# Step 0 of a top-p attention search: one row maximum between two masks, two exponentials and logits ahead of the kept pair

### What is the reference?

```python
def _adj_from_feats(Xa, W1, W2, W3):
    logits = (Xa @ W1) @ W2 @ (Xa @ W3).T / TAU           # 2048 x 2048
    idx = argsort(-logits); vals = take(logits, idx)
    k_i = sum(cumsum(softmax(vals)) < 0.9, axis=1) + 1     # top-p per row
    masked = where(rank < k_i, logits, -inf)
    return softmax(masked, axis=1)

for s in range(2):
    A = _adj_from_feats(Xa, W1, W2, W3)
    Xf = Rf @ Xf; Xb = Rb @ Xb; Xa = A @ Xa
    Z = Z + (Xf @ U1[s] + Xb @ U2[s] + Xa @ U3[s])
```

### What was edited?

In step 0, in the groups that have a group after them, the row maximum of tile T+5 was taken after the second probe round, ahead of both masks of the second pair. It now stands between those two masks. For the kept pairs that begin with tiles 2 and 6, the exponentials of tile u+8 (10 and 14) and the logits of tile u+9 (11 and 15) were issued inside the pair's work; both now stand ahead of it, on ScalarE and on TensorE.

```diff
+        def ahead_of_kept(u):
+            return u > 0 and u % G4 == 2 and u + 2 * G4 < NT
...
# ScalarE
                     pu_copy(j)
...
+                if ahead_of_kept(u):
+                    exps(u + 2 * G4)
                 if u >= 0:
                     kept_columns(u, 0, 2)
                 if j < NT:
                     p_columns(j + 1)
                 if u >= 0:
                     kept_columns(u, 2, 4)
-                    if u + 2 * G4 < NT:
+                    if u + 2 * G4 < NT and not ahead_of_kept(u):
                         exps(u + 2 * G4)
...
# VectorE
-            def keep_pair(s, k):
+            def keep_pair(s, k, between=None):
...
                     mask(t, main)
+                    if between and t == T:
+                        between()
...
-                            keep_pair(s, k + h)
+                            keep_pair(s, k + h, (lambda: row_max(T + G4 + 1)) if h == 1 and more else None)
...
-                            if n == half * h + 1 and more:
+                            if n == half * h + 1 and more and (s == 1 or h == 1):
                                 row_max(T + G4 + 2 * h + 1)
...
# TensorE
                     p_u(j)
+                if ahead_of_kept(u):
+                    logits(u + 2 * G4 + 1)
                 if u >= 0:
                     transpose_kept(u, 0, 2)
...
                 if u >= 0:
-                    if u + 2 * G4 + 1 < NT:
+                    if u + 2 * G4 + 1 < NT and not ahead_of_kept(u):
                         logits(u + 2 * G4 + 1)
                     ax(u, NT // 2, NT)
```

### What did one profiled run look like?

How to read it: one execution, slowest core, us unless ns; L and a number is a source line. 1 busy time by engine, 2 the same in 40 slices (tenths; PEclk the granted TensorE clock), 3 DMA queues, 4 the chain that set the end, 5 groups by cost and what they waited for, 6 DMA issues and landing times.

```text
span 1534.3 us, 13659 instructions
## 1 busy us (share of the span) xinstructions
PE 1158.2 (75%) x4532; PEld 812.7 (53%) x4532; DVE 1222.1 (80%) x1946; ACT 560.6 (37%) x1244; POOL 241.3 (16%) x149
## 2 busy tenths in 40 slices
PE   3788898499683989991598669840980559999998
PEld 2455677377562745440355334520650447888887
DVE  2699877887796079998899989998999891777774
ACT  3454444245121256950466555640110133211110
POOL 0000010110110010221011002100110440544430
PEclk9988999799896999996699879975995789999999
DMA  5022210111100010220001000100020000122211
GB/s 165 1 96 103 76 64 30 58 59 50 59 11 4 11 58 1 89 82 34 1 35 69 35 1 35 69 35 0 28 83 0 26 1 0 59 93 92 86 71 38
DMA packets 22598, 73.22 MB, mean 48 GB/s; under 512 B 2896, under 2 KB 11024, under 8 KB 16368
## 3 DMA queue, kind: packets, MB, share of 16 engines
q1 hardware_dynamic: 16192, 60.86, 11.3%
q10 hardware_dynamic: 4608, 6.29, 1.1%
q0 software_dynamic: 1712, 5.12, 1.0%
HBM read 63.87 MB, written 8.39 MB: 47 GB/s over the span
## 4 chain that ended last, share of the span: by engine, by line
DVE 55%; PE 33%; issue 5%; ACT 4%; DVEq 1%; POOL 1%; DMA 1%; ACTq 0%; POOLq 0%
PE pM L1359 28%; DVE junk L862 16%; DVE low L904 5%; DVE top L906 5%; DVE low L960 3%; DVE nmax L840 3%; PE pL L1359 3%; PE pM L1469 2%; DVE low L944 2%; DVE em L969 1%; DVE em L933 1%; ACT ew L502 1%; DVE low L958 1%; DVE stats L801 1%; DVE junk L962 1%
## 5 line engine op out<-in xcount | busy, mean ns | idle before, releaser
L1469 PE MATMUL pM<-ident,em 128*128 128x128 f32 x448 | 67.4, 300 | 251.6 <-DVE dinv L1153 250.6
L1359 PE MATMUL pM<-g,adjb 128*128 128x512 f32 x512 | 222.9, 592 | 0.5 <-ACT g L592 0.5
L560 ACT ACTIVATE emt<-pM 128x512 f32<-128x512 f32 x128 | 70.6, 596 | 390.8 <-PE pM L1469 390.8
L862 DVE SCALAR_TENSOR_TENSOR junk<-ew,cur 128x2048 uint8<-128x2048 f32 x88 | 203.3, 2365 | 3.7 <-issue 2.9
L1469 PEld LDWEIGHTS pM<-ident,em 128*128 128x128 f32 x448 | 58.5, 155 | 267.7 <-DVE dinv L1153 258.4
L1359 PEld LDWEIGHTS pM<-g,adjb 128*128 128x128 f32 x512 | 97.2, 190 | 117.6 <-issue 115.8
L1359 PE MATMUL pM<-r,emt 128*128 128x256 f32 x512 | 129.8, 410 | 8.2 <-ACT emt L560 8.2
L1359 PE MATMUL pM<-xc,adjb 128*128 128x257 f32 x512 | 123.3, 396 | 7.4 <-ACT ew L502 5.1
L1359 PE MATMUL pM<-xc,emt 128*128 128x256 f32 x512 | 124.6, 398 | 3.4 <-ACT emt L560 2.4
L1359 PEld LDWEIGHTS pM<-r,emt 128*128 128x128 f32 x512 | 104.0, 207 | 31.6 <-issue 9.8
L1359 PEld LDWEIGHTS pM<-xc,adjb 128*128 128x128 f32 x512 | 100.9, 200 | 27.6 <-issue 6.3
(11 more groups left out here) (299 smaller groups left out, 2009.6 us busy)
## 6 DMA issues: line engine op xcount, KB each, us to landing
adjb<-in_adjt SPq DMA_DIRECT2D x48, 1024.0 KB, 4.9
pu_spill<-pub ACTq DMA_DIRECT2D x16, 256.0 KB, 2.2
pub<-pu_spill SPq DMA_DIRECT2D x16, 256.0 KB, 5.1
r<-in_x SPq DMA_DIRECT2D x1, 2048.0 KB, 8.4
z_spill<-aux POOLq DMA_DIRECT2D x16, 128.0 KB, 2.1
xc<-z_spill POOLq DMA_DIRECT2D x1, 2048.0 KB, 9.5
g<-in_x SPq DMA_DIRECT2D x1, 2048.0 KB, 11.2
out_x<-ew ACTq DMA_DIRECT2D x16, 128.0 KB, 1.7
```

What stands on the lines that cost most here:

```text
L560: act.activation(emt[:, 4 * c:4 * c + 4, :], pT[1 - c % 2][:, :], ACT.Copy).then_inc(s_et, 1)
L862: passes.append(mark(dve.scalar_tensor_tensor(like_ew(junk[:, t % 2, :], t), ew_of(t), cur[:, col(t), 0:1], ew_of(t), ALU.is_ge, ALU.mult, ...
L1359: return pe.matmul(out, lhs, rhs, start=(k == 0), stop=(k == n - 1))
L1469: ins = pe.transpose(pT[1 - c % 2][:, m * P:(m + 1) * P], columns(em_of(T), T, i), ident[:, :])
```

### How fast was the old version?

| what | value |
|---|---|
| median of 3 runs | 1531.19 us (1530.53 to 1543.28) |
| profiled execution | 1536.44 us, its span 1534.3 us |
| VectorE busy | 1222.1 us, 80% |
| TensorE busy | 1158.2 us, 75% |
| ScalarE busy | 560.6 us, 37% |
| chain that ended last | VectorE 55%, TensorE 33%, issue 5%, ScalarE 4% |

### What happened to the run time?

About level: a run takes 0.48% less time than it did.

The changed kernel took 1527.84 us (median of 20 runs, 1523.83 to 1533.85) against 1535.77 us of the kernel before (20 runs, 1530.53 to 1543.28): ratio 0.9952, 95% interval 0.9941 to 0.9963. It is 0.5% faster, and outside the predicted range of 1514 to 1526 us. The first three runs of the kernel before had put its median at 1531.19 us.

A forecast was written before the change was run, and what follows sets the result against it. VectorE was taken to set step 0's pace, apart from a few waits. Gains of 6.1 us at tile 11 and about 6 at tile 15, 12 in sum, led from 1531.19 to 1519.5 us, range 1514 to 1526.

The forecast's parts named there:

- That VectorE waits for the last tile's logits because the exponentials before them stand behind a kept pair's copies: Step 0, row maxima: VectorE's waits of 9.35 and 9.7 us arise because ScalarE runs two kept-pair copies before the exponentials.
- Tile 11's maximum 6.1 us sooner: Step 0: with tile 10's exponentials after the copy ending at 228.02, tile 11's row maximum starts near 232.4 instead of 238.49.
- the 2.0 us counted from the start of the logits to the maximum: Tile 11, step 0: time from the logits' start to their row maximum, taken as unchanged, after 2.1 us from exponentials to logits.
- only moves: TensorE's wait for the exponentials shifts place, so the kept pair's transposes and products start about 5 us later, ending some 3 later.
- Tile 15's the same: Second such place in step 0, tiles 14 and 15: built alike, should give about 6 us.
- All of it carried to the end: Both gains in step 0, 12 us in sum, lie on the chain that ends last.
- The pair's delay is absorbed: Kept pair ending some 3 us later costs nothing: TensorE idled 19.93 us before the next pair; earlier release takes 6.
- The moved row maximum gives nothing: Between the masks: no gain, since TensorE's order sets when masks get transposes, wherever the 2.3 us pass lies.
- The base: Time of the kernel before from which the forecast started: 1531.19 us, the median of its first three runs.

### Why was the prediction right about the waits and wrong in its size?

The main cause of the gain is the forward move of the exponentials and logits. With it alone the kernel took 1528.87 us, ratio 0.9954, against 0.9952 for the whole change. The prediction missed by 8.3 us (1527.84 for 1519.5): about 4.6 of them are a base taken too low, and about 3.8 a gain forecast too large, 7.9 us for 11.7. The main cause of the lost gain is TensorE's clock: in the profile the logits of tile 11 took 3.61 us instead of 1.92, those of tile 14 3.41 instead of 1.90, 3.2 us together on the chain. With 12 transposes of the identity in each of the waits in front of tiles 10, 12 and 14, the same change brought 12.1 us (1536.69 to 1524.60; 10.15 in the two profiles, from the first transposes of tile 0 to step 1's first probe), and the same filling without the change nothing that can be measured (ratio 1.0003, 0.9988 to 1.0018).

- **That VectorE waits for the last tile's logits because the exponentials before them stand behind a kept pair's copies: right.** Those two waits fell from 9.35 and 9.69 us to 5.19 and 5.39, on the chain that ends last.
- **Tile 11's maximum 6.1 us sooner: mis-sized, 4.5.** The step that failed is the 2.0 us counted from the start of the logits to the maximum, as before; it was 3.71. The prediction had said that TensorE's wait for the exponentials "only moves". It grew from 0.97 to 3.21 us, because the pair's transposes and first products, which filled most of the wait for the exponentials, now stand behind the logits, and the granted clock in that stretch was 0.63 instead of 1.00. With 16 transposes in the wait the logits took 1.92 us again and this place gave 6.1 us.
- **Tile 15's the same: right in size,** 5.9 us from the copy on, with the same idle time of 3.21 us and no fall of the clock. That the clock held is luck as far as the runs show: in the changed kernel with those 12 transposes ahead of tiles 10, 12 and 14, and this wait as empty as before, these logits took 2.64 us instead of 1.91. One wait had cost the clock and its twin had not, so the size of a wait alone doesn't tell.
- **All of it carried to the end: wrong by 2.8 us.** Logits that the change doesn't touch (tile 14) ran 1.5 us longer, on the chain, in the profiles of both kernels that had the forward move and no filling, and in none of a kernel without the move. Another 1.1 us went behind tile 15's maximum: a pass of VectorE beside a GpSimd addition, 2.83 instead of 2.35 us, and register loads, 0.6 us more. These two were read in the trace and not tried by themselves.
- **The pair's delay is absorbed: right.** It ended 3.7 us later after the first transposes of step 0, where some 3 were forecast. The masks wait 15.0 us in all, 14.9 before, and TensorE still stood idle for 11.68 us when the next pair came.
- **The moved row maximum gives nothing: right.** Alone it measured 0.9992 (0.9975 to 1.0009).
- **The base: too low by 4.6 us.** The forecast of 1519.5 started from 1531.19, the median of three runs; twenty gave 1535.77. From there the same gain of 11.7 us leads to 1524.1, and a range as wide as the one given would have held the measured 1527.84. With the base as it was, a gain of the forecast size would also have ended inside the range; both misses together ended outside.

The Trainium skill's page "TensorE: Matmul & The Clock Gate", part 1, section "What's actually happening", says that the lower clock is TensorE's default and activity releases it. The trace agrees: the matmuls of tile 11's logits started 0.40 to 0.43 us apart behind 3.21 us of idleness, and 0.22 us apart when transposes stood in that wait. Idleness is not all of it: behind the same 3.21 us the logits of tile 15 ran 0.22 us apart.

### What carries over to other kernels?

When an operation is moved to a place where its engine must wait for another, price the wait twice: the time itself, and on TensorE what the idle time does to the clock of the work right behind it, which may be on the critical path. A gain at one place can be lost at an operation that nobody touched, so follow the marks of the chain to the end of the stage before adding up. And when three runs of a kernel scatter by more than the change is worth, the forecast is a ratio, and its base deserves a wide range.

### What did the runs show of the hardware that was not expected?

- The clock differs between executions of one kernel, and the time with it: of the 20 runs of the changed kernel the six fastest (1523.83 to 1524.85 us) had a mean granted clock of 0.898 or 0.899, the two slowest (1532.93 and 1533.85) 0.890 and 0.891.
- An idle time as short as 2.42 us, ahead of tile 10's logits, was followed by matmuls at the lower level in every kernel that left it empty (2.85 to 3.20 us for 1.90). In these the first three matmuls started 0.21 to 0.23 us apart and the last four 0.42 to 0.43, so the clock fell when TensorE was busy again. 12 transposes in the wait, which left 1.11 us idle, kept the logits at the higher level in all three kernels that had them. Ahead of tile 12's logits the same 2.42 us did nothing to the clock before the change or after it.
- A pass of `settle` and a GpSimd addition held each other up, and the one that started first went first. Six times in the profiles the addition started 0.04 us ahead of the pass: it took 0.71 to 0.73 us and the pass 2.83 or 2.84 instead of 2.35. Ten times it started 0.37 to 1.91 us into the pass: the pass took 2.35 us and the addition ended about 2.94 us after the pass had begun. One of these, in the changed kernel with 12 transposes in each of the waits ahead of tiles 10, 12 and 14, first GpSimd, then VectorE:

```profile
361.53 2.39 POOL L388 TENSOR_TENSOR aux<-xc,ta 128x256 f32<-128x256 f32 x1 [29.48 <-ACT ta L580]
```

```profile
360.98 2.35 DVE L910 SCALAR_TENSOR_TENSOR low<-ew,cur 128x2048 f32<-128x2048 f32 x1
```

The Trainium skill's "GPSIMD Engine Reference", section "1. Specifications", says that GpSimd shares its SBUF interfaces with VectorE and that VectorE's instructions with two SBUF inputs contend for them. This pass reads the exponentials of its tile as both inputs, and the trace agrees.
